# Two wide projections started inside the drain of the attention stage

### What does this kernel compute?

```python
x = x + xattn(layernorm(x), ctx, ctx, ...)       # 16 heads, 2048 keys per batch
# self attention layer (x: [16, 128, 512]), then its two wide projections
h = layernorm(x)
n = layer_norm(h, ln1_scale, ln1_bias)
q, k, v = n @ wq, n @ wk, n @ wv
attn = performer_causal_attention(q, k, v)       # relu features, causal, num / den
h2 = attn @ wo + h
y = layer_norm(h2, ln2_scale, ln2_bias)
y = gelu(y @ w1 + b1) @ w2 + b2                  # w1: 512 x 2048, w2: 2048 x 512
x = x + h2 + y
# feed-forward layer with weights and rows rounded to FP4 in blocks of 16
xn = layernorm(x)
x = x + fp4_linear(silu(fp4_linear(xn, w_gate)) * fp4_linear(xn, w_up), w_down)
```

### What does the change do?

`mlp_phase` becomes `mlp_stage`, which runs in the block of the first phase with the same PSUM banks and with SBUF addresses that self attention has done with; its semaphores belong to the first phase, and the identity that is already loaded is used. `drain(s)` is the number of a drain step of self attention (0, 1, 2). In these steps each queue also takes work of the projections: SyncE loads the first weights, rows and constants, ScalarE and GpSimd split the weights of blocks 0 to 2, TensorE transposes the first four tiles and computes the hidden products of blocks 0 and 1. The raw weights are requested up to four blocks ahead, the residual rows are loaded later, and the pieces of the first group are quantised one block later.

```diff
--- before.py
+++ after.py
@@ -295,8 +295,14 @@
         step(Tile(B // UNROLL, k))
 
 
+def drain(s):
+
+    return s.k if isinstance(s.n, int) and s.n == B // UNROLL else None
+
+
 def self_stage(nc, sc, banks, att, x, wo, bo, ln1, w_qkv, wo2, ln2, resid, y2, id_t, ones):
 
+    stage = Stage()
     eps_k = 0.001
     weights = (wo, *w_qkv, wo2)
     w_t = [[sc.at(f"s_w{n}_{k}", [P, DC, D], F32R, kb + 8 * k) for k in range(2)]
@@ -376,6 +382,10 @@
         def step(s):
             if s.exists():
                 load_tile(sp, s)
+            if drain(s) == 0:
+                stage.after.load_first(sp)
+            elif drain(s) is not None:
+                stage.after.load_weights(sp, drain(s) + 1)
             e = s.back(4)
             if e.exists():
                 sp.wait_ge(r_ready, START + e.count(plus=1))
@@ -384,9 +394,6 @@
                 sp.dma_start(y2_v[e.n][e.k], z_out[:, e.ring(2)]).then_inc(z_stored[e.ring(2)], 16)
 
         pipeline(nc, sp, step, 4, first=2)
-        for k in range(2):
-            sp.wait_ge(r_stored[k], START + 8 * B)
-            sp.wait_ge(z_stored[k], START + 8 * B)
 
 
 
@@ -425,7 +432,12 @@
             pool.tensor_tensor(z_out[:, e.ring(2)], zs[:], rows["b2"][:], ALU.add).then_inc(z_ready, 1)
 
     def gpsimd(pool):
-        pipeline(nc, pool, lambda s: pool_step(pool, s), 3, first=1)
+        def step(s):
+            if drain(s) is not None:
+                stage.after.weights_lo(pool, drain(s))
+            pool_step(pool, s)
+
+        pipeline(nc, pool, step, 3, first=1)
 
 
 
@@ -462,7 +474,18 @@
         def step(s):
             if s.exists():
                 input_hi(act, s)
+            if drain(s) == 0:
+                stage.after.weights_hi(act, 0)
+            if drain(s) == 1:
+                stage.after.weights_hi(act, 1)
+                for j in range(3):
+                    stage.after.input_hi(act, 0, j, stage.after.first_tr[j])
             act_step(act, s)
+            if drain(s) == 1:
+                stage.after.input_hi(act, 0, 3, stage.after.first_tr[3])
+                stage.after.weights_hi(act, 2)
+                act.wait_ge(stage.after.loaded, START + 32)
+                stage.after.gelu(act, 0, 0)
 
         act_step(act, Tile(0, 1))
         weights_hi(act, 4)
@@ -518,6 +541,11 @@
             dve.wait_ge(rden_ready, START + e.count(plus=1))
             await_count(dve, anT_lo, e.count())
             dve.tensor_tensor(an[:], bank[3], rden[:], ALU.mult).then_inc(an_ready, 1)
+        if drain(s) == 1:
+            for j in range(3):
+                stage.after.input_lo(dve, 0, j, stage.after.first_tr[j])
+        if drain(s) == 2:
+            stage.after.hidden_lo(dve, 0, 0)
         e = s.back(2)
         if e.exists():
             dve.wait_ge(set_up, START + 3)
@@ -537,6 +565,10 @@
         if e.exists():
             mask_products(dve, e, 2)
             mask_products(dve, e, 3)
+        if drain(s) == 1:
+            stage.after.input_lo(dve, 0, 3, stage.after.first_tr[3])
+        if drain(s) == 2:
+            stage.after.hidden_lo(dve, 0, 1)
         e = s.back(3)
         if e.exists():
 
@@ -626,6 +658,10 @@
                 pe.wait_ge(qT_ready, START + e.count(plus=1))
                 pe.wait_ge(kT_ready, START + e.count(plus=1))
                 query_keys(pe, e, 0)
+            if drain(s) == 1:
+                pe.wait_ge(v_ready, START + B)
+                for j in range(3):
+                    stage.after.turn(pe, 0, j, stage.after.first_tr[j])
             if s.exists():
                 input_product(pe, s)
             e = s.back(1)
@@ -635,6 +671,9 @@
             if e.exists():
                 await_count(pe, an_ready, e.count())
                 query_keys(pe, e, 2)
+            if drain(s) == 1:
+                pe.wait_ge(stage.after.yT_lo, START + 1)
+                stage.after.turn(pe, 0, 3, stage.after.first_tr[3])
             e = s.back(3)
             if e.exists():
                 pe.wait_ge(anT_hi, START + e.count(plus=1))
@@ -660,6 +699,10 @@
                     mm = pe.matmul(bank[4][j * DH:(j + 1) * DH, :], ones[:],
                                    am[:, j].rearrange("p g s -> p (g s)"), start=True, stop=True)
                 mm.then_inc(nd, 1)
+            if drain(s) == 1:
+                pe.wait_ge(stage.after.yT_lo, START + MT)
+                stage.after.hidden(pe, 0, 0, first=True)
+                stage.after.hidden(pe, 0, 1, first=True)
             e = s.back(1)
             if e.exists():
                 turn_features(pe, e)
@@ -672,19 +715,21 @@
         turn_features(pe, Tile(0, 0))
         pipeline(nc, pe, step, 3, first=2)
 
-    s = Stage()
-    s.load_weights, s.load_first_rows, s.load_last_rows, s.load_tile = (
...
@@ -752,6 +797,7 @@
 
         q = q_stage(nc, sc, bank, x, wq, bq, q_all, id_t, raw[2])
         late = self_stage(nc, sc, bank, attT, x, wo, bo, ln1, w_qkv, wo2, ln2, resid, y2, id_t, ones)
+        late.after = mlp_stage(nc, sc, bank, late, y2, w1, b1, w2, b2, w_ff, resid, x2, wq_ff, id_t)
         FIRST, SECOND = Tile(0, 0), Tile(0, 1)
 
         def rows(j):
@@ -840,6 +886,7 @@
             late.load_weights(sp, 4)
             sp.wait_ge(stored, START + 16 * B)
             late.sync(sp)
+            late.after.sync(sp)
 
         @block.gpsimd
         def _(pool):
...
+def mlp_stage(nc, sc, banks, before, y2, w1, b1, w2, b2, w_ff, resid, x2, wq_ff, id_t):
+
+    wf = [[[sc.at(f"m_w{n}_{f}_{k}", [P, DC, P] if n == 1 else [P, D], F32R, kb + 4 * (n - 1) + 2 * k)
+            for k in range(2)] for n in (1, 2)]
+          for f, kb in enumerate((147, 131, 155, 163, 171, 179, *range(1, 81, 8)))]
+    w_raw = sc.at("m_w_raw", [P, 2, 2, D], F32, 139)
+    ff_src = sc.at("m_ff_src", [P, 2, QW], F32, 201)
+    ff_dst = sc.at("m_ff_dst", [P, 2, QW], F32, 101)
+    sc4 = [sc.at(f"m_ff_scale{k}", [P, QW // BLOCK], F32, 104 + 0.125 * k) for k in range(4)]
+    ff_mag = sc.at("m_ff_mag", [P, QW], F32, 105.5)
...
+    y_t = sc.at("m_y", [P, MT, D], F32, 187)
+    r_t, out_t = sc.at("m_r", [P, MT, D], F32, 81), sc.at("m_out", [P, MT, D], F32, 89)
+    yT = [sc.at(f"m_yT{k}", [P, DC, MT * S], F32R, 107 + 8 * k) for k in range(2)]
+    hf = sc.at("m_hf", [P, 2, MT * S], F32, 195)
+    hT = [sc.at(f"m_hT{k}", [P, 2, MT * S], F32R, 123 + 4 * k) for k in range(2)]
...
+    AHEAD = 3
+
+    def weight_halves(f):
+
+        return [(w_raw[:, f % 2, 0].rearrange("p (c n) -> p c n", c=DC), wf[f][0]), (w_raw[:, f % 2, 1], wf[f][1])]
+
+
+
+    def load_weights(sp, f):
+        if f == 0:
+            sp.wait_ge(before.w_ready, START + 5)
+        await_count(sp, w_ready, 2 * (f - 1))
+        sp.dma_start(w_raw[:, f % 2, 0].rearrange("p (c n) -> p c n", c=DC), w1[f]).then_inc(w_loaded[f % 2], 16)
+        sp.dma_start(w_raw[:, f % 2, 1], w2[:, f]).then_inc(w_loaded[f % 2], 16)
...
+    def load_first(sp):
+
+        load_weights(sp, 0)
+        load_weights(sp, 1)
+        sp.wait_ge(before.attT_lo, START + B)
+        sp.wait_ge(before.xbo_ready, START + B)
+        for k in range(2):
+            sp.wait_ge(before.z_stored[k], START + 32)
+        sp.dma_start(y_t[:], y_v[0]).then_inc(y_loaded, 16)
+        sp.dma_start(b2_t[:], b2.to_broadcast([P, D])).then_inc(loaded, 16)
+        sp.wait_ge(before.y_ready, START + B)
+        sp.dma_start(b1_t[:], b1).then_inc(loaded, 16)
+        load_ff(sp, 0, 0)
+        load_ff(sp, 0, 1)
+
+    def sync(sp):
+        def macro(m, first=False, last=False):
+            if not first:
+                sp.wait_ge(out_ready, START + m * MT)
+                sp.dma_start(r_t[:], r_v[m]).then_inc(r_loaded, 16)
+                sp.dma_start(x2_v[m - 1], out_t[:]).then_inc(stored, 16)
             for f in range(FT):
+                if first and f and f + AHEAD + 1 < FT:
+                    load_weights(sp, f + AHEAD + 1)
+                if 2 <= f < QPER:
+                    load_ff(sp, m, f)
+                if f == 1 and not last:
+                    sp.wait_ge(turned, START + m * MT + MT)
+                    if first:
+                        for k in range(2):
+                            sp.wait_ge(before.r_stored[k], START + 8 * B)
+                            sp.wait_ge(before.z_stored[k], START + 8 * B)
+                        sp.dma_start(r_t[:], r_v[0]).then_inc(r_loaded, 16)
...
+    def weights_lo(pool, f):
+        for n, (raw, w) in enumerate(weight_halves(f)):
+            pool.wait_ge(w_hi, START + 2 * f + n + 1)
+            pool.tensor_tensor(w[1][:], raw, w[0][:].bitcast(F32), ALU.subtract).then_inc(w_ready, 1)
+
+    def gpsimd(pool):
+        for f in range(AHEAD, FT):
+            weights_lo(pool, f)
+        pool.wait_ge(loaded, START + 32)
+        with looped(nc, pool, 0, NM) as m:
+            pool.wait_ge(r_loaded, START + m * 16 + 16)
+            for j in range(MT):
+                pool.tensor_tensor(r_t[:, j], r_t[:, j], b2_t[:], ALU.add).then_inc(rb_ready, 1)
+
+
+
+    def weights_hi(act, f):
```

(208 more changed lines are left out.)

196 lines of the change are left out of this document (removed).

### What does the profiler show before the change?

How to read it: one execution, slowest core, us unless ns; L and a number is a source line. 1 busy time by engine, 2 the same in 40 slices (tenths; PEclk the granted TensorE clock), 3 DMA queues, 4 the chain that set the end, 5 groups by cost and what they waited for, 6 DMA issues and landing times. The chain is left out here.

```text
span 3684.9 us, 77849 instructions
## 1 busy us (share of the span) xinstructions
PE 3496.2 (95%) x31956; PEld 2691.7 (73%) x31956; DVE 1791.2 (49%) x3434; ACT 1108.5 (30%) x1264; POOL 2035.2 (55%) x1174
## 2 busy tenths in 40 slices
PE   7999999999999999999999999879995899869999
PEld 5777777777777777777777777657773687758887
DVE  5423233333233332333332333578884766669997
ACT  2233333333333333333333333421112322221111
POOL 2286867876877868678768777324442400013332
PEclk9999999999999999999999999999997999979999
DMA  3111011010100110111101001211113322130000
GB/s 130 61 49 33 27 41 35 34 44 26 43 33 27 49 37 27 41 33 36 44 19 49 33 27 42 69 43 47 57 38 105 129 73 74 55 106 24 17 23 18
DMA packets 83657, 174.74 MB, mean 47 GB/s; under 512 B 7216, under 2 KB 43440, under 8 KB 74160
## 3 DMA queue, kind: packets, MB, share of 16 engines
q1 hardware_dynamic: 82800, 168.27, 13.5%
q10 hardware_dynamic: 576, 2.10, 0.2%
HBM read 136.53 MB, written 33.82 MB: 46 GB/s over the span
## 5 line engine op out<-in xcount | busy, mean ns | idle before, releaser
L990 DVE TENSOR_REDUCE x_maxima<-a_bank 128x1 f32<-128x512 f32 x960 | 593.5, 683 | 1236.4 <-PE a_bank L1113 1236.4
L92 PE MATMUL a_bank<-x_wv,x_ctx 128*128 128x512 f32 x3072 | 744.9, 397 | 2.5 <-DVE x_maxima L984 2.5
L92 PE MATMUL a_bank<-x_ctx,x_wk 128*128 128x512 f32 x3072 | 741.7, 395 | 1.0 <-POOL x_ctx L853 1.0
L767 POOL TENSOR_TENSOR x_pairs<-x_probsT 128x1024 f32<-128x1024 f32 x240 | 571.8, 2382 | 242.9 <-ACT x_probsT L920 238.5
L92 PEld LDWEIGHTS a_bank<-x_wv,x_ctx 128*128 128x128 f32 x3072 | 564.5, 188 | 173.0 <-DVE x_maxima L990 42.2
L92 PEld LDWEIGHTS a_bank<-x_ctx,x_wk 128*128 128x128 f32 x3072 | 564.7, 188 | 142.0 <-issue 19.0
L920 ACT ACTIVATE x_probsT<-a_bank 128x2048 f32<-128x2048 f32 x256 | 481.7, 1882 | 361.1 <-PE a_bank L1127 296.8
L914 ACT ACTIVATE x_v<-a_bank 128x512 f32<-128x512 f32 x256 | 152.9, 597 | 608.3 <-PE a_bank L92 608.3
L910 ACT ACTIVATE x_k<-a_bank,x_bk 128x512 f32<-128x512 f32 x256 | 176.2, 688 | 505.6 <-PE a_bank L92 505.6
L853 POOL TENSOR_TENSOR x_ctx<-x_ctx_raw,x_ctx 128x2048 fp32r<-128x2048 f32 x64 | 295.9, 4624 | 5.0
L1113 PE MATMUL a_bank<-x_k,x_q_max 32*128 32x512 f32 x2048 | 283.5, 633 | 12.8 <-ACT x_k L910 12.8
(11 more groups left out here) (201 smaller groups left out, 3898.9 us busy)
## 6 DMA issues: line engine op xcount, KB each, us to landing
x_ctx_raw<-in_ctx SPq DMA_DIRECT2D x64, 1024.0 KB, 5.0
m_ff_src<-in_w_ff SPq DMA_DIRECT2D x44, 192.0 KB, 2.4
wq_ff<-m_ff_dst SPq DMA_DIRECT2D x44, 192.0 KB, 1.9
m_w_raw<-in_w SPq DMA_DIRECT2D x32, 256.0 KB, 3.1
q_x<-in_x SPq DMA_DIRECT2D x16, 256.0 KB, 4.3
q_all<-q_out SPq DMA_DIRECT2D x16, 256.0 KB, 2.2
x_q_max<-q_all SPq DMA_DIRECT2D x16, 256.0 KB, 5.5
x_q<-q_all SPq DMA_DIRECT2D x16, 256.0 KB, 2.7
```

Source lines behind the costliest of these rows:

```text
L92: mm = pe.matmul(out, lhs[a], rhs[b], start=first and n == 0, stop=last and n == 2)
L767: eng.tensor_tensor(pairs[:], probsT[:, s % 2, :, 0:2], probsT[:, s % 2, :, 2:4], ALU.add).then_inc(paired, 1)
L990: dve.tensor_reduce(maxima[:, c, g * HG + j:g * HG + j + 1], banks[:, j], AX.X, ALU.max).then_inc(maxed, 1)
```

### What were the times without the change?

| | |
|---|---|
| time, median of 3 (lowest, highest) | 3682.28 us (3681.78, 3683.94) |
| profiled execution, its own time | 3686.7 us |
| its span | 3684.9 us |
| TensorE matmuls busy | 3496.2 us (95%) |
| VectorE / ScalarE / GpSimd busy | 1791.2 / 1108.5 / 2035.2 us |

### Faster or slower?

Run time went down by 1.3%.

The changed kernel takes 3636.39 us, median of 4 runs (3633.53 to 3640.51), against 3682.81 us for the kernel before on the same chip (3681.78 to 3683.94): a ratio of 0.9872, 95% interval 0.986 to 0.9884, 46.4 us less. The forecast was 3646 us, 3638 to 3655: the direction is right, the size lies 1.6 us outside the range. That is less than the scatter of the runs, two of which (3638.49 and 3640.51 us) lie inside it.

The account below looks back on a forecast made before the run. TensorE sets the time and stands idle around the change (waits of 25.0 and 7.6 us). The first output product comes 37 to 38 us earlier, less 1 us given back: 3646 us, 8 times in 10 between 3638 and 3655.

Parts of the forecast that it names:

- the overlap: Between self attention and projections: transposes and hidden products go into TensorE's waits; first output product near 2795.5, 37 to 38 us earlier.
- The step that failed: Behind the first output product: the work of the first group stays as it is; no gain was forecast there.
- The give-back in group 1: In group 1 VectorE's quantised pieces move one hidden block later, all eleven staying inside the group; 1 us given back.
- The 14.2 us of waits: TensorE's waits for the hidden low parts in the first group, put down to VectorE quantising eleven pieces there.
- The way to a slower time: First group: inserted splits and late weights stall in-order queues, some 3 us in each of 16 blocks, 3693 us; slower 0.02.

### Why was the prediction right in direction and too small?

The forecast was 3646 us, between 3638 and 3655; the changed kernel took 3636.39 us.

**The main cause of the gain is the overlap, and its sum came out right.** Before, TensorE had 38.5 us between the end of self attention's last product and the first output product of the projections, 25.0 of them in one wait. After the change it has none. The prediction said that the first output product would start 37 to 38 us earlier; it starts 37.7 us earlier (2833.01 to 2795.29). Three parts make it up. With all work of the projections put behind the drain, and only the barrier and its set-up gone, those 38.5 us became 27.9. With the loads and weight splits inside the drain they became 15.7. With the transposes and the hidden products in TensorE's waits they became zero. In the measured time these three kernels were 23.8, 35.7 and 46.4 us below the kernel before. So early loads and weight splits are worth 11.9 us and the work in the waits 10.7. The 23.8 us hold the 10.6 us of the stretch and 5 to 6 us of the tiles' new places (next point); the rest, about 7, no run takes apart.

**That the sum fits to a few tenths is partly luck.** The prediction let the last product of self attention start 1 us later than before and take at most its 5.46 us. It started 3.4 us later (2789.09 to 2792.47) and took 2.98, so two errors of some 2.4 us cancel. Of the 3.4 us, 2.4 were there long before the drain, as the same instruction of VectorE shows in the middle of self attention, of before and of after:

```profile
2564.61 3.34 DVE L517 RECIPROCAL s_rden<-a_bank 128x512 f32<-128x512 f32 x1
```

```profile
2566.98 3.34 DVE L540 RECIPROCAL s_rden<-a_bank 128x512 f32<-128x512 f32 x1
```

With only small tiles of the projections moved in the kernel before, the same instruction comes at 2567.88, so such a lag needs no work in the drain. The drain itself became 1 us longer, as predicted, and counted from there the gain is some 40 us. The short last product is not sure either: with the transposed rows and the GELU tiles moved 64 bytes, in the same schedule, it took 4.45 us, at a granted clock of 0.63 instead of 1.00.

**The step that failed is that the work behind the first output product was taken to last as long as before.** The prediction said that the work of the first group stays as it is, and gave groups 2 to 4 and the feed-forward layer no change at all, without a reason. In the profiled executions groups 2 to 4 took 275.3 us instead of 286.0. Their products run faster: 5.44 us for a block of a hidden and an output product instead of 5.56, with the granted clock at 1.00 in both and no waits. 48 blocks make 5.8 us that the forecast did not hold; with them alone it would have been about 3640 us, inside the range. The other 4.9 us lie mostly at waits and at what the clock did behind them. The cause of the 5.8 us is not the schedule. In the kernel before, the transposed rows and the GELU tiles start 64 bytes past a multiple of 128, because 448 bytes of small tiles are allocated ahead of them; the change gave all tiles new places, and both operands now start at a multiple of 128. With those small tiles moved behind the operands, the kernel before took 3677.43 us, 6.1 us less, and 2.72 us for each product. With the operands moved 64 bytes down (and one scratch tile out of their way), the changed kernel went back to 2.80 and 2.76 us, and to 3641.47 us, 5.1 us more. The Trainium skill, in SBUF — State Buffer, section Operand start alignment, asks that an operand starts at a multiple of its element size, and says that this is about legality and not speed. Both places keep that rule, and they differ in speed.

**The give-back in group 1 was too small.** The prediction gave 1 us back, because VectorE quantises the pieces of group 1 one hidden block later; group 1 takes 4.1 us longer (97.6 to 101.7). The 14.2 us of waits that the prediction counted for this group reach into group 2; group 1 alone had 11.2. After the change TensorE waits 13.1 us there, and two of its products behind a wait take 4.42 and 5.31 us instead of about 3.0. The longer of the two follows a late piece: the third piece of the feed-forward weights is requested at 2810.84, after the residual rows and the next rows, 1024 KB each, at 2806.03 and 2806.46. The timeline of the changed kernel shows VectorE waiting for that piece, then TensorE for VectorE:

```profile
2806.03 0.39 SPq L1465 DMA_DIRECT2D m_r<-resid  x1
2806.46 0.51 SPq L1466 DMA_DIRECT2D m_y<-y  x1
...
2810.84 0.47 SPq L1431 DMA_DIRECT2D m_ff_src<-in_w_ff  x1
...
2818.82 0.55 DVE L1347 TENSOR_REDUCE m_ff_scale<-m_ff_src 128x24 f32<-128x384 f32 x1 [2.42 <-DMA m_ff_src<-in_w_ff]
...
2826.80 5.31 PE L92 MATMUL a_bank<-m_w,m_hT 128*128 128x512 f32 x12 [4.01 <-DVE m_hT L1549]
```

The same stretch in windows of 20 us (busy time and count of TensorE, its weight loads, VectorE, ScalarE, GpSimd; granted clock, DMA share, GB/s):

```profile
2800.00:2820.00 20.00, 16.64 (x65) 12.91 (x65) 16.96 (x23) 7.08 (x12) 10.85 (x9) 0.91 0.65 231
2820.00:2840.00 20.00, 15.99 (x61) 12.67 (x60) 18.96 (x37) 4.72 (x8) 7.77 (x6) 0.83 0.32 107
```

After the wait of 4.01 us the twelve matmuls take 5.31 us instead of 2.88: the granted clock has dropped to its lower level, 1.2 GHz, for most of them (0.52 of full speed from 2826.8 to 2832.0 us). In the kernel before no such drop lies in group 1 (1.00 from 2833 to 2931 us). The late piece alone is not enough for the loss: with the transposes and hidden products put behind the drain the loads come in the same order and VectorE waits 2.8 us for the same piece, but the granted clock is 1.00 over the group, which takes 96.8 us. In the same schedule with the operands moved 64 bytes the long products are there again, and group 1 takes 103.2 us. So the loss came in both traces of this schedule and not in that one. No run moved the loads, and what brings the clock down here stays open.

**A smaller term.** The rest of the kernel, taken as unchanged, was 3.9 us shorter behind the last group in the profiled execution. Why this part, the feed-forward layer, is shorter stays open: it was so in each profiled kernel without the barrier between self attention and the projections (461.6 to 464.4 us against 467.3 and 468.3 in the two with it).

**The way to a slower time did not come.** It was that late weights would set the pace of the first group in all its 16 blocks. TensorE waited for a split weight once, for 1.5 us.

### What carries over to other kernels?

At a border between two stages, count what the pacing engine lacks in order: the barrier, the loads, and the first links of the new chain. Here each was worth about 10 us, the last by putting work into waits that the old stage has anyway. When a change moves tiles, compare the spacing of the same instructions in a stretch without waits, at the same clock, before and after: a difference there does not come from the schedule. Moving the tiles alone then shows whether their place does it; here a few small tiles allocated ahead of matmul operands were behind it.

### What did the runs show of the hardware?

- A matmul of 128x512 (`float32r`) follows the last one after 226.7 ns (2.72 us for twelve) when its operands start at a multiple of 128 bytes, and after 230 to 233 ns (2.76 and 2.80 us) when the transposed rows, as the moving operand, or the GELU tile, as the stationary one, start 64 bytes past one. Both directions were tried, with one shift only, on these two operands together. Other shifts, each operand alone, and the feed-forward layer were not tried.
- In the rows shown here TensorE's next twelve matmuls behind waits of 4.0 to 7.9 us took 4.53 to 5.46 us, at the lower level of the granted clock for a part or all of them (0.50 over the 5.46 us), and 2.88 us where no wait stood before them. Shorter waits went either way: in the changed kernel alone 4.42 us behind a wait of 1.90 us and 4.61 behind 2.09, but 3.02 behind 2.25 and 2.98 behind 2.84.
- Two hidden products that had to wait for the rows took 7.59 us in the kernel before and 8.37 with the loads alone in the drain, but 5.75 with everything behind the drain, at a granted clock of 0.74, 0.66 and 1.00. Inside the drain they took 5.75.
